# Two FFN layers around attention: routing logits with tokens on partitions, one-pass counts, one-hots of 128 slots

**Trace summary.** How to read it: one execution, slowest core, us unless ns; L and a number is a source line. 1 busy time by engine, 2 the same in 40 slices (tenths; PEclk the granted TensorE clock), 3 DMA queues, 4 the chain that set the end, 5 groups by cost and what they waited for, 6 DMA issues and landing times. The chain is left out here.

```text
span 2053.5 us, 35937 instructions
## 1 busy us (share of the span) xinstructions
PE 1919.4 (93%) x12476; PEld 1698.7 (83%) x12476; DVE 1424.7 (69%) x3036; ACT 775.8 (38%) x1356; POOL 444.1 (22%) x353
## 2 busy tenths in 40 slices
PE   5999999999999995799999995999999999999996
PEld 4888888888888884699999984787888888888885
DVE  6675767767677673778777656676676777767773
ACT  6333433333333331344444435433333333333331
POOL 0001132322323233011111110000132232332322
PEclk9999999999999997899999997999999999999998
DMA  7423344444444433734544405522444344443531
GB/s 232 109 38 66 109 123 115 117 116 108 123 114 116 116 86 77 183 98 136 145 132 123 115 28 181 152 32 55 109 114 121 105 124 116 113 120 104 124 108 21
DMA packets 154366, 227.09 MB, mean 111 GB/s; under 512 B 23892, under 2 KB 102292, under 8 KB 154004
## 3 DMA queue, kind: packets, MB, share of 16 engines
q1 hardware_dynamic: 120804, 182.51, 29.8%
q0 software_dynamic: 33024, 43.01, 12.1%
q10 hardware_dynamic: 432, 0.20, 0.1%
HBM read 170.09 MB, written 63.44 MB: 114 GB/s over the span
## 5 line engine op out<-in xcount | busy, mean ns | idle before, releaser
L117 PE MATMUL f_bank<-f_xth,f_w_part 128*128 128x512 f32 x2560 | 869.7, 399 | 0.0
L117 PEld LDWEIGHTS f_bank<-f_xth,f_w_part 128*128 128x128 f32 x2560 | 481.2, 188 | 97.8
L117 PEld LDWEIGHTS f_bank<-f_w_part,f_h_part 128*128 128x128 f32 x3840 | 503.0, 189 | 45.9 <-ACT f_xn_or_y L1106 10.4
L117 PE MATMUL f_bank<-f_w_part,f_h_part 128*128 128x256 f32 x3840 | 516.5, 284 | 12.1 <-DVE f_h_part L390 7.7
L117 PE MATMUL f_bank<-f_xtl,f_w_part 128*128 128x512 f32 x1280 | 502.6, 393 | 0.0
L367 ACT ACTIVATE f_x_or_hidden<-f_bank 128x512 f32<-128x512 f32 x320 | 191.9, 600 | 678.3 <-PE f_bank L117 678.3
L374 DVE TENSOR_TENSOR f_x_or_hidden<-f_x_or_hidden,f_bank 128x512 f32<-128x512 f32 x320 | 219.0, 684 | 296.0 <-ACT f_x_or_hidden L367 167.1
L117 PEld LDWEIGHTS f_bank<-f_xtl,f_w_part 128*128 128x128 f32 x1280 | 240.8, 188 | 37.4
L941 DVE TENSOR_TENSOR f_w_part<-f_w_raw,f_w_part 128x768 fp32r<-128x768 f32 x248 | 236.0, 952 | 36.7 <-ACT f_w_part L899 36.6
L390 DVE TENSOR_TENSOR f_h_part<-f_x_or_hidden,f_h_part 128x512 fp32r<-128x512 f32 x320 | 221.4, 692 | 29.8 <-ACT f_h_part L383 14.0
L899 ACT ACTIVATE f_w_part<-f_w_raw 128x768 fp32r<-128x768 f32 x248 | 209.1, 844 | 0.0
(11 more groups left out here) (205 smaller groups left out, 1932.2 us busy)
## 6 DMA issues: line engine op xcount, KB each, us to landing
f_w_raw<-in_expert_w SPq DMA_DIRECT2D x248, 384.0 KB, 3.0
at_k_stack<-k_rows SPq DMA_DIRECT2D x189, 64.0 KB, 2.6
at_q_stack<-q_rows SPq DMA_DIRECT2D x21, 512.0 KB, 7.5
table<-f_xn_or_y SPq DMA_DIRECT2D x16, 512.0 KB, 4.2
q_rows<-at_q_part SPq DMA_DIRECT2D x32, 256.0 KB, 2.6
k_rows<-at_k_part SPq DMA_DIRECT2D x32, 256.0 KB, 8.7
f_x_or_hidden<-in_x SPq DMA_DIRECT2D x8, 512.0 KB, 6.7
x_after_ffn<-f_xn_or_y POOLq DMA_DIRECT2D x8, 512.0 KB, 5.9
```

The lines of the kernel that those rows point to most:

```text
L117: ins = pe.matmul(out, lhs[a], rhs[b], start=first and n == 0, stop=last and n == 2, skip_group_check=True)
```

**Timings so far.**

| | before |
|---|---|
| median time | 2056.37 us |
| time of the profiled execution | 2055.59 us |
| its span | 2053.5 us |
| TensorE busy | 1919.4 us (93%) |
| VectorE busy | 1424.7 us (69%) |
| ScalarE busy | 775.8 us (38%) |
| GpSimd busy | 444.1 us (22%) |
| mean granted clock of TensorE | 0.977 |

**Computes.**

```
x = x + 0.5 * ffn(layernorm(x))
x = x + attention(layernorm(x))
x = x + 0.5 * ffn(layernorm(x))

def ffn(x):                                   # 16 experts
    logits = x @ gate_w.T                     # [4096, 16]
    scores = softmax(logits, axis=-1).T
    topk_weight, topk_idx = top_k(scores, 512)          # 512 tokens for each expert
    xg = x[topk_idx]
    h = gelu(xg @ Wg.T) * (xg @ Wu.T)                   # 1024 hidden features
    eo = (h @ Wd.T) * topk_weight
    out = zeros.at[topk_idx].add(eo)
    return out + gelu(x @ Sg.T) * (x @ Su.T) @ Sd.T     # shared expert, 512 hidden features
```

**Change tried.** Logits: the gate is no longer padded to 128 columns and no longer the stationary operand. The tokens are, 128 at a time, and the 16 columns of the gate move; the result has tokens on partitions, so the copy by ScalarE and the turn by TensorE go. Counts: both operands of the count's product are fp32r, and the count column is read twice so that there are two moving columns. Ranks: the small products of the ranks stand behind the downward product, except the first. One-hots: 128 slots and four columns in place of 64 slots and eight, so the result of the find has its last form and the placing products and a copy go.

```diff
-HALF = P // 2
-COLS = CAP // HALF
+COLS = CAP // P
...
 class Finder:
     def code(self, dve, x, n):
         wide = [P, NT, COLS]
...
     def onehot(self, dve, x, n, k):
-        wide = [P, self.PIECE, HALF]
+        wide = [P, self.PIECE, P]
...
     def find(self, pe, n, bank):
         for t in range(NT):
-            ins = pe.matmul(bank[0:HALF, 0:2 * COLS], self.r.ONEHOT[:, t, :],
+            ins = pe.matmul(bank[:, 0:2 * COLS], self.r.ONEHOT[:, t, :],
                             self.r.CODE[:, t, :, :].rearrange("p k v -> p (k v)"), start=t == 0, stop=t == NT - 1)
...
-    def copy(self, dve, n, bank):
-        dve.tensor_copy(self.r.FOUND[:]..., bank[0:HALF, 0:2 * COLS]...).then_inc(self.copied, 1)
-    def place(self, pe, n, bank):
-        pe.matmul(bank[:, HALF:HALF + COLS], self.con["ident"][0:HALF, :], half[0], start=True, stop=False)
-        pe.matmul(bank[:, HALF:HALF + COLS], self.con["upper"], half[1], start=False, stop=True).then_inc(self.placed, 1)
     def index(self, dve, n, bank, q):
-        dve.wait_ge(self.placed, n + 1)
-        dve.tensor_copy(self.r.PLACED[:].rearrange("p c v -> p (c v)"), bank[:, HALF:HALF + COLS]).then_inc(self.read, 1)
+        dve.wait_ge(self.found, n + 1)
+        found = bank[:, 0:2 * COLS].rearrange("p (c v) -> p c v", v=2)
+        dve.tensor_copy(self.r.ROW[:], found[:, :, 0]).then_inc(self.hit, 1)
...
 def ffn_prepare
-    G = [m.sb(f"gate_part{s}", [P, DC, P], F32R) for s in range(2)]
-    LP, TL = p.BANKS[4:6], p.BANKS[6:8]
+    G = [m.sb(f"gate_part{s}", [P, DC, E], F32R) for s in range(2)]
+    LP = p.BANKS[6:8]
...
# VectorE
         def logits(b):
-            dve.wait_ge(tl_ready, b + 1)
-            dve.tensor_copy(r.LG[:, rows(b), :], TL[b % 2][:].rearrange("p (t e) -> p t e", e=P)[:, :, 0:E])
+            dve.wait_ge(lt_ready, b + 1)
+            dve.tensor_copy(r.LG[:, rows(b), :].rearrange("p t e -> p (t e)"), LP[b % 2][:, 0:TPB * E])
...
-            if b > 1:
-                logits(b - 2)
+            if b > 0:
+                logits(b - 1)
...
# ScalarE
-        def logits(b):
-            nc.scalar.activation(LS[b % 2][:], LP[b % 2][:], ACT.Copy).then_inc(ls_ready, 1)
...
# TensorE
         def logits(b):
             pe.wait_ge(lo_ready, DC * (b + 1))
-            for c in range(DC):
-                last = split3(pe, LP[b % 2][:], [G[k][:, c, :] for k in range(2)],
-                              [block_of(x, c, b) for x in (r.XTH, r.XTL)], c == 0, c == DC - 1)
-        def logits_turn(b):
-            for t in range(TPB):
-                last = pe.transpose(TL[b % 2][:, t * P:(t + 1) * P], LS[b % 2][:, t * P:(t + 1) * P], con["ident"])
+            for t in range(TPB):
+                for c in range(DC):
+                    last = split3(pe, LP[b % 2][:, t * E:(t + 1) * E],
+                                  [block_of(x, c, b)[:, t * P:(t + 1) * P] for x in (r.XTH, r.XTL)],
+                                  [G[k][:, c, :] for k in range(2)], t == 0 and c == 0,
+                                  t == TPB - 1 and c == DC - 1)
...
 def ffn_shared_and_route
+    CNT = m.sb("count", [P, 1], F32R)
+    SAME = m.sb("same_rounded", [P, P], F32R)
...
         def count(r_):
-            pe.matmul(RP[1][:, 0:1], con["same"], CNT[:], start=True, stop=True).then_inc(count_ready, 1)
+            pe.matmul(RP[1][:, 0:2], SAME[:], CNT[:].broadcast_to([P, 2]), start=True, stop=True).then_inc(count_ready, 1)
...
             if k >= 0:
-                p.shared_up(pe, n, lambda: step(k))
+                p.shared_up(pe, n, (lambda: step(0)) if k == 0 else None)
...
             if n > 1:
                 p.shared_down(pe, n - 1)
+            if k > 0:
+                step(k)
...
# VectorE, step(k)
-            if k in (4, 5):
-                for c in range(2, 5) if k == 4 else range(5, COLS):
-                    rc.step(dve.scalar_tensor_tensor(COL[:], RANK, float(c * HALF + 1), COL[:], ALU.is_ge, ALU.add))
+            if k == 4:
+                for c in range(2, COLS):
+                    rc.step(dve.scalar_tensor_tensor(COL[:], RANK, float(c * P + 1), COL[:], ALU.is_ge, ALU.add))
...
             if k == AT_FIND:
-                fd.copy(dve, 0, RP[0])
-            if k == AT_FIND + 1:
                 fd.index(dve, 0, RP[0], 0)
...
 def ffn_experts
# VectorE
-                    if u == 3 and not final:
-                        fd.copy(dve, e, TP[0])
# TensorE
-                    if u == 3 and not final:
-                        fd.place(pe, e, TP[0])
...
 class Resident
-        self.ONEHOT = m.sb("onehot", [P, NT, HALF], BF16)
+        self.ONEHOT = m.sb("onehot", [P, NT, P], BF16)
```

More of the change, by code:

```diff
@@ L284, in __init__ @@
         self.con, self.r = con, r
-        self.made, self.hit, self.found, self.copied, self.placed, self.read, self.idx_ready = (
-            m.sem(n) for n in ("onehot_made", "code_hit", "found", "found_copied", "placed", "placed_read", "idx_ready"))
+        self.made, self.hit, self.found, self.idx_ready = (
+            m.sem(n) for n in ("onehot_made", "code_hit", "found", "idx_ready"))
     def code(self, dve, x, n):
@@ L294, in code @@
                           ALU.is_equal).then_inc(self.hit, 1)
-        dve.wait_ge(self.hit, n + 1)
+        dve.wait_ge(self.hit, 2 * n + 1)
         dve.tensor_tensor(self.r.CODE[:, :, :, 0], self.r.HIT[:], self.con["row"].unsqueeze(2).broadcast_to(wide),
@@ L312, in find, with index @@
         for t in range(NT):
-            ins = pe.matmul(bank[0:HALF, 0:2 * COLS], self.r.ONEHOT[:, t, :],
+            ins = pe.matmul(bank[:, 0:2 * COLS], self.r.ONEHOT[:, t, :],
                             self.r.CODE[:, t, :, :].rearrange("p k v -> p (k v)"), start=t == 0, stop=t == NT - 1)
         ins.then_inc(self.found, 1)
-    def copy(self, dve, n, bank):
+    def index(self, dve, n, bank, q):
         dve.wait_ge(self.found, n + 1)
-        at_least(dve, self.placed, n)
-        dve.tensor_copy(self.r.FOUND[:].rearrange("p h c v -> p c h v"),
-                        bank[0:HALF, 0:2 * COLS].rearrange("p (c h v) -> p c h v", h=2, v=2)).then_inc(self.copied, 1)
-    def place(self, pe, n, bank):
-        pe.wait_ge(self.copied, n + 1)
-        half = [self.r.FOUND[:, h].rearrange("p c v -> p (c v)") for h in range(2)]
-        pe.matmul(bank[:, HALF:HALF + COLS], self.con["ident"][0:HALF, :], half[0], start=True, stop=False)
-        pe.matmul(bank[:, HALF:HALF + COLS], self.con["upper"], half[1], start=False, stop=True).then_inc(self.placed, 1)
-    def index(self, dve, n, bank, q):
-        dve.wait_ge(self.placed, n + 1)
-        dve.tensor_copy(self.r.PLACED[:].rearrange("p c v -> p (c v)"), bank[:, HALF:HALF + COLS]).then_inc(self.read, 1)
-        dve.wait_ge(self.read, n + 1)
-        dve.scalar_tensor_tensor(self.r.IDX[q][:], self.r.PLACED[:, :, 1], float(P), self.r.PLACED[:, :, 0], ALU.mult,
+        found = bank[:, 0:2 * COLS].rearrange("p (c v) -> p c v", v=2)
+        dve.tensor_copy(self.r.ROW[:], found[:, :, 0]).then_inc(self.hit, 1)
+        dve.wait_ge(self.hit, 2 * (n + 1))
+        dve.scalar_tensor_tensor(self.r.IDX[q][:], found[:, :, 1], float(P), self.r.ROW[:], ALU.mult,
                                  ALU.add).then_inc(self.idx_ready, 1)
@@ L408, in ffn_prepare @@
     GR = m.sb("gate_raw", [P, DC, E])
-    G = [m.sb(f"gate_part{s}", [P, DC, P], F32R) for s in range(2)]
-    LS = [m.sb(f"logits_t{s}", [P, BLK]) for s in range(2)]
+    G = [m.sb(f"gate_part{s}", [P, DC, E], F32R) for s in range(2)]
     TP = [p.BANKS[2 * s:2 * s + 2] for s in range(2)]
-    LP, TL = p.BANKS[4:6], p.BANKS[6:8]
+    LP = p.BANKS[6:8]
     x_loaded = [m.sem(f"x_loaded{s}") for s in range(4)]
@@ L417, in ffn_prepare @@
     xt_ready, hi_ready, lo_ready = m.sem("xt_ready"), m.sem("hi_ready"), m.sem("lo_ready")
-    lt_ready, ls_ready, tl_ready, lg_ready = (m.sem("lt_ready"), m.sem("ls_ready"),
-                                              m.sem("tl_ready"), m.sem("lg_ready"))
+    lt_ready, lg_ready = m.sem("lt_ready"), m.sem("lg_ready")
     tab = table.rearrange("(t p) c -> p t c", p=P)
@@ L469, in logits @@
         def logits(b):
-            dve.wait_ge(tl_ready, b + 1)
-            dve.tensor_copy(r.LG[:, rows(b), :],
-                            TL[b % 2][:].rearrange("p (t e) -> p t e", e=P)[:, :, 0:E]).then_inc(lg_ready, 1)
+            dve.wait_ge(lt_ready, b + 1)
+            dve.tensor_copy(r.LG[:, rows(b), :].rearrange("p t e -> p (t e)"),
+                            LP[b % 2][:, 0:TPB * E]).then_inc(lg_ready, 1)
         for t in range(TPB):
@@ L477, in vector @@
         gc = Chain(dve, gate_split)
-        gc.step(dve.memset(G[0][:].bitcast(F32), 0.0))
-        gc.step(dve.memset(G[1][:].bitcast(F32), 0.0))
         for b in range(-2, NB):
@@ L490, in vector @@
                 dve.wait_ge(gate_loaded, 16)
-                gc.step(dve.tensor_copy(G[0][:, :, 0:E], GR[:]))
-                gc.step(dve.tensor_tensor(G[1][:, :, 0:E], GR[:], G[0][:, :, 0:E].bitcast(F32), ALU.subtract))
```

(70 more changed lines are left out.)

**After the run.** New time over old: 1.0106, so slower.

The changed kernel takes 2078.85 us (median; 2074.79 to 2082.69) beside 2056.85 us for the kernel before on the same chip: a ratio of 1.0106, 95% interval 1.0084 to 1.0128, 22.0 us slower. The profiled execution has a span of 2073.0 us.

The account below looks back on a forecast made before the run. The prediction took TensorE to bound the kernel where most of the change acts, without idle time in the experts' stage. Its terms, 28 - 20 + 12 - 9 - 4 = +7 us, gave 2063 us, 2040 to 2082 in 8 of 10 cases.

Parts of the forecast that it names:

- Logits: First stage: 24 small products replace six 512-column products and four turns a block; loads set their pace, about same time, 0.
- The late low half: Experts' second unit: low half comes 1.1 us later, TensorE stands 0.9 to 1.0 us; 15 experts, two layers, +28 us.
- The find: Experts' stage: loads of 128 columns instead of 64 cost nothing more or 0.8 us each; taken 0.4, +12 us.
- The placing products: Experts' stage: these products go, at most 0.75 us each, 0.65 us with overlap: -20 us.
- Counts and ranks: Search: one-pass counts save about 0.14 us, 31 times a layer, -9 us; ranks' products moved, fewer comparisons, -4 us.
- a rival: Full-width one-hot loads no slower than narrow, late low half half absorbed: -19 us, 2037 us; faster by over 0.3%: 0.22.

**Why the prediction was right in direction and missed the main cause.**

The forecast was 2063 us, 7 us slower, in a range of 2040 to 2082; measured were 2078.85 us, 22 us slower. The time lies inside the range by luck, since two errors of opposite sign met in it. The main cause of the outcome is a step that the forecast put at zero: the logits. With the old logits put back into the changed kernel it took 2032.77 us, so the new ones cost 46.1 us, and the rest of the change wins 24 us. The runs with one part put back stand beside a kernel before of 2055.23 us, the changed kernel beside one of 2056.85 us, so differences between them are good to some 2 us.

- **Logits: forecast 0, measured +46 us.** The step that failed said that weight loads set the pace of the 24 small products of a block and that the time stays about the same. That the moving columns don't set it is borne out: at full clock a product of 16 columns starts every 0.112 us, and one of 128 columns does too. What the step missed is the clock. With six products of 512 columns a block the clock had risen to full in the first stage (1.00 from 1280 us). With 24 of 16 columns TensorE was busy for 10.00 of 10 us, stretch after stretch, at 0.50. At the half level a block's logits take 5.1 us in place of about 2.1 us, and all else on TensorE is slow too, up to the first units of the shared expert: the stretch from softmax to first count grew from 8.9 to 13.0 us. Before, a block came every 4.54 us, with ScalarE busy nearly all of it; after, TensorE bounds the stage with a block every 6.74 us. With the old logits put back the clock stood at 1.00 again in the second layer's first stage. With the gate padded to 128 moving columns, the same number of products and loads, the kernel was about 20 us faster by the medians (2058.4 us, and 2042.9 us at best), and in its trace a block with its turns took 6.74 us at the half clock and 3.53 us at the full one. So at the full clock TensorE would need less than the 4.54 us of a block before, and by this estimate the narrow form would cost nothing. Some 2 us more are a longer wait: VectorE now takes the last block's logits ahead of the first hidden product, and with the old logits the waits for the low half were 28.3 us, not 30.3. That makes nearly the whole loss the clock's by estimate; measured directly is the part that the padding won back, and a kernel whose clock stays at full from the first block to the last was not traced.

- **The late low half: forecast +28 us, measured +23 us.** The forecast read a slack of 0.2 us in the second unit of an expert, 1.1 us more of one-hots ahead of it, and a wait of 0.9 to 1.0 us in each of 30 experts. Two one-hots now take 2.35 us, as estimated, the first unit absorbs its share, and TensorE waits 0.68 us in the second, not 0.9 to 1.0. The slack of 0.2 us had been read at the first weight load; the first product behind that load started, in the kernel before, at 329.95 us, 0.42 us after the low half was done (329.53 us), and 1.1 us less 0.42 us is 0.68 us (an estimate from these rows; the row of that product stands below). With the one-hots built 2, 1, 1 over three units the kernel took 2055.78 us, 23.1 us less.

```profile
329.95 1.61 PE L117 MATMUL f_bank<-f_w_part,f_h_part 128*128 128x256 f32 x12
```

- **The find: forecast +12 us, measured about -7 us.** A find of 32 products with loads of 128 columns takes 0.96 us, one with loads of 64 columns took 1.18 us; 0.22 us in 30 finds is 6.6 us. The sign was wrong; the 0.4 us a find was a middle between nothing and 0.8 us, and no run shows a price of that kind. The moving columns of a find product fell from 16 to 8 at the same time, and no run tells their share from that of the load. The Trainium skill has a rule on it, in "TensorE: Matmul & The Clock Gate", section "Weight-path perf modes — Fast Weight Load (FWL) and DoubleRow": a load of 128 weights that are not float32 is fast. The trace agrees for bf16: such a load is recorded with 96 ns and one of 64 columns with 113 ns. The forecast had this only as a rival.

- **The placing products: forecast -20 us.** Two products of 64 rows took 0.75 us an expert by their rows. The one-hots as a whole win 10.0 us: with 64 slots put back the kernel took 2088.86 us. With 23 us lost in waits and 7 won in the find, the rest, some 26 us, is that of the placing products, of the work ahead of the first find, where four comparisons went, and of small things; the parts were not measured one by one. An estimate from the traces: the stretch from the first find to attention is 2.8 us shorter than with 64 slots, though it holds some 10 us of waits and wins 3.3 us in the finds, which leaves 9.5 us a layer, 19 us in all, for the placing products. The forecast of this term was about right.

- **Counts and ranks: forecast -13 us, about -12 to -14 us by the runs.** No run put them back alone. If the parts add up to the whole they make 22.0 - 46.1 + 10.0 = -14.1 us. With the 64 slots put back and only counts and ranks changed behind the first stage, the first layer took 6.2 us less from first count to first find, 12.4 us in two layers. A count went from 0.277 to 0.166 us, and the waits for the ranks' products, 3.3 and 1.8 us over both layers, are gone.

Without the logits the forecast was +7 us and the runs show -24 us. Of these 31 us the find makes 19, the placing products and small things 6, the waits 5 and the counts 1. That error and the missed 46 us of the logits have opposite signs, which is why a forecast with both in it lies only 16 us off. The shares are differences of medians and of rows, each good to some 2 us.

**What to carry to other kernels.**

Ask what a change of form does to the clock, and not only how many products and loads there are: where a few wide products gave way to many narrow ones here, the engine started from the half clock and stayed there, though it never stood idle. In such a stage price each form at both clocks. And where VectorE's side work stands ahead of a product that TensorE needs, read the slack of each unit, not the stage's mean: 0.2 us of slack in one unit of eight made 23 us, and to move one piece by one unit gave it back.

**What the runs showed of the hardware.**

- TensorE was busy without a gap from 30 to 72 us, in the first layer's first stage, and ran at the pace of the half clock nearly all of it. The Trainium skill, "TensorE: Matmul & The Clock Gate", section "Part 1: The HAM clock gate (the "warmup" mystery)", ties the full clock to the engine being busy. Here busy as the profile counts it was not enough: 10.00 of 10 us at 0.50 with products of 16 columns, three stretches in a row. The measurement decides. Zeros that padded the products from 16 to 128 moving columns won about 20 us by the medians, but the clock rose in only one of the two layers of the trace.
- The granted clock can read 1.00 where the pace is that of half: in the first layer up to 66 us a small product started every 0.213 us, the same as in the second layer at 0.50. The pace of like instructions is the better witness.
- An fp32r product of 16 columns with its own load of 128 columns starts every 0.112 us at full clock, as does one of 128 columns, and one of 256 columns in the downward product takes 0.12 us (1.45 us for 12). So from 16 to 128 the moving columns don't set the pace; what these products share is the load. In bf16 the same load and 8 columns take 0.030 us (0.96 us for 32).
